# Soft-MoE / state-space macaron block: the gated tokens turned one iteration ahead, and a new order of work in the fill iterations

**Trace summary.** How to read it: one execution, slowest core, us unless ns; L and a number is a source line. 1 busy time by engine, 2 the same in 40 slices (tenths; PEclk the granted TensorE clock), 3 DMA queues, 4 the chain that set the end, 5 groups by cost and what they waited for, 6 DMA issues and landing times.

```text
span 962.9 us, 23680 instructions
## 1 busy us (share of the span) xinstructions
PE 854.1 (89%) x8469; PEld 684.0 (71%) x8469; DVE 734.3 (76%) x2153; ACT 675.9 (70%) x969; POOL 646.6 (67%) x832
## 2 busy tenths in 40 slices
PE   2589999999999999998675689999999999999997
PEld 2367778777888777887573467777777777777775
DVE  6678888888888888886454678888888888888862
ACT  2467888888888888885243477777877777777762
POOL 4757888987777777775204677777777777777640
PEclk9689999999999999999886799999999999999999
DMA  4543333345545544433891254344444434444442
GB/s 128 118 96 68 75 69 63 70 89 119 105 106 110 123 90 79 79 72 66 210 260 29 47 84 78 78 83 81 88 90 90 79 74 82 85 84 90 91 84 50
DMA packets 297553, 88.19 MB, mean 92 GB/s; under 512 B 246048, under 2 KB 297376, under 8 KB 297504
## 3 DMA queue, kind: packets, MB, share of 16 engines
q1 hardware_dynamic: 295968, 87.13, 43.8%
q10 hardware_dynamic: 1536, 0.42, 0.2%
HBM read 22.31 MB, written 4.39 MB: 28 GB/s over the span
## 4 chain that ended last, share of the span: by engine, by line
PE 66%; ACT 10%; DVE 8%; issue 5%; POOL 3%; DMA 2%; DVEq 0%; POOLq 0%; ACTq 0%; SPq 0%
PE bankP L1210 16%; PE bankS L1200 9%; PE bankA L1100 5%; ACT E_dh L727 4%; PE bankA L1103 3%; PE bankL L346 2%; PE bankL L348 2%; PE bankL L347 2%; PE bankT L1172 2%; DVE E_dl L1067 2%; PE bankL L1180 2%; PE bankT L1258 2%; ACT bankL L732 2%; PE bankS L346 2%; PE bankS L348 2%
## 5 line engine op out<-in xcount | busy, mean ns | idle before, releaser
L1210 PE MATMUL bankP<-w2s,hT 128*128 128x128 f32 x2048 | 268.2, 280 | 0.0
L1210 PEld LDWEIGHTS bankP<-w2s,hT 128*128 128x128 f32 x2048 | 246.1, 194 | 0.0
L719 ACT ACTIVATE E_c<-bankL,nrowmax,lscale 128x512 f32<-128x512 f32 x128 | 99.4, 777 | 71.1 <-DVE nrowmax L966 70.0
L727 ACT ACTIVATE E_dh<-bankL,lscale 128x512 f16<-128x512 f32 x128 | 80.9, 683 | 95.9 <-PE bankL L1180 95.9
L599 POOL TENSOR_TENSOR E_cp<-E_c,E_cp 128x1024 f16<-128x1024 f32 x64 | 136.2, 2128 | 5.1
L1067 DVE TENSOR_TENSOR E_dl<-bankL,E_dh 128x512 f16<-128x512 f32 x128 | 82.4, 685 | 33.8 <-ACT bankL L732 33.7
L964 DVE TENSOR_REDUCE rowmax<-bankL 128x1 f32<-128x512 f32 x128 | 87.4, 683 | 16.6 <-PE bankL L348 16.1
L581 POOL TENSOR_TENSOR xnp<-xn,zero 128x256 f16<-128x256 f32 x64 | 39.4, 616 | 81.7 <-issue 53.0
L712 ACT ACTIVATE hT<-bankS,hscale 128x512 f32<-128x512 f32 x128 | 84.3, 685 | 10.0 <-PE bankS L348 7.2
L589 POOL TENSOR_TENSOR turn<-zero 128x1 f32<-128x1 f32 x64 | 12.4, 194 | 116.9 <-DVE slots_n L1018 116.2
L1200 PEld LDWEIGHTS bankS<-xnp,E_dh 128*128 128x128 f16 x1024 | 62.8, 99 | 31.9 <-issue 24.3
(11 more groups left out here) (316 smaller groups left out, 2316.4 us busy)
## 6 DMA issues: line engine op xcount, KB each, us to landing
toep_early<-resp_dram SPq DMA_DIRECT2D x20, 512.0 KB, 5.3
toep_late<-resp_dram SPq DMA_DIRECT2D x12, 512.0 KB, 7.1
x<-in_L_attn_x SPq DMA_DIRECT2D x8, 512.0 KB, 5.6
out_x<-x SPq DMA_DIRECT2D x32, 128.0 KB, 2.6
xT<-xnp SPq DMA_TRANSPOSE x64, 2.6
sT<-slp SPq DMA_TRANSPOSE x64, 3.1
E_cT<-E_cp SPq DMA_TRANSPOSE x64, 4.4
raw_w<-in_L_ffn_w SPq DMA_DIRECT2D x2, 256.0 KB, 5.6
```

Source lines behind the costliest of these rows:

```text
L719: act.activation(E_c[:, t, :], bankL[:, t, :], ACT.Exp, bias=nrowmax[:, t:t + 1], scale=lscale[:, 0:1]).then_inc(Ec_s[t], 1)
L727: e = act.activation(E_dh[:, t, :], bankL[:, t, :], ACT.Exp, scale=lscale[:, 0:1])
L1210: e = pe.matmul(bankP[:, s * D:(s + 1) * D], hT[:, k, s * P:(s + 1) * P], w2s[:, k, :], start=(k == 0 and s == 0), stop=(k == HT - 1), ski ...
```

**Starting point.**

- time, median of 3 (lowest to highest): 961.97 us (961.87 to 964.65)
- profiled execution: its own time, its span: 964.85 us, 962.9 us
- TensorE (PE) busy: 854.1 us, 89%
- VectorE (DVE) busy: 734.3 us, 76%
- ScalarE (ACT) busy: 675.9 us, 70%
- GpSimd (POOL) busy: 646.6 us, 67%
- chain that ended last: PE, ACT, DVE, issue, POOL: 66%, 10%, 8%, 5%, 3%

**Task.**

```python
def ffn(x):                                   # x is LayerNorm of the stream
    xn, se = rms_norm(x, gamma_x), rms_norm(slot_embeds, gamma_slot)
    logits   = einsum('bsd,etd->bset', xn, se)
    dispatch = softmax(logits, axis=1)        # over the tokens
    slots    = einsum('bsd,bset->betd', xn, dispatch)
    processed = gelu(slots @ w1) @ w2
    combine  = softmax(logits, over all slots)
    return einsum('bnd,bsn->bsd', processed, combine)

def mixer(x):                                 # x is LayerNorm of the stream
    xn = layernorm(x) * ln_g + ln_b
    x_proj, z = split(xn @ in_w.T + in_b)
    y = long_convolution(x_proj, A_log, B, C, log_dt) * silu(z)
    return clip(y @ out_w.T + out_b + x, -10, 10)

# x: [32, 256, 128]; 512 slots; hidden width 512
x = x + 0.5 * ffn(layernorm(x))
x = x + mixer(layernorm(x))
x = x + 0.5 * ffn(layernorm(x))
```

**Patch.** TensorE transposes the gated tokens of batch i+4 in iteration i, between the projections of hidden tiles 2 and 3, and no longer at the head of iteration i+1; the copy to `mT` moves on VectorE to a place ahead of `E_dl`, and the update with the mixer's output goes ahead of `procl`. Iteration -1 dispatches batch 0 ahead of the logits and row maxima of batch 1; iteration -2 normalises between the two row maxima. Set-up work moves: the gains of the slots, the split of w1, the decay and the gains of the mixer, the scale of the input weights, and the powers on ScalarE.

```diff
@@ -571,6 +571,7 @@
             def xn_parts(base, i, par, has):
                 nxt = 1 - par
                 if has(2):
+                    pool.wait_ge(ncmax_s, i + (base + 3))
                     pool.wait_ge(Ec_s[TT - 1], i + (base + 3))
                     if has(0):
                         pool.wait_ge(EcT_s[par], turned(base, i, par))
@@ -618,6 +619,8 @@
                 if i_is(i, -3):
                     pool.wait_ge(se_floor, 1)
                     pool.tensor_tensor(sef[:, :], ms[:, :], mhalf[:, :], ALU.pow).then_inc(se_scale, 1)
+                if i_is(i, -2):
+                    w1_parts()
                 if i_is(i, 1):
                     pool.wait_ge(n2_s, 1)
                     pool.tensor_tensor(nrm[:, :], n2[:, :], mhalf[:, 0:1], ALU.pow).then_inc(nrm_s, 1)
@@ -627,9 +630,9 @@
                     pool.wait_ge(b2_s, 1)
                     pool.tensor_tensor(rf[:, :], f2[:, :], mhalf[:, 0:1], ALU.pow)
                     pool.tensor_tensor(rb[:, :], b2[:, :], mhalf[:, 0:1], ALU.pow).then_inc(rb_s, 1)
-                    w1_parts()
+                if i_is(i, -2):
                     decay()
-                if i_is(i, -2):
+                if i_is(i, -1):
                     gains()
                 if has(-1):
                     mixer_tokens(i, 1 - par, has)
@@ -654,6 +657,7 @@
             def body2(i, par, has):
                 if i_is(i, -4):
                     pool.wait_ge(z_s, NB)
+                    residual(i, has)
                     pool.wait_ge(y_s, NCH + BANKS)
                 if has(4):
                     if has(3):
@@ -662,7 +666,7 @@
                     pool.tensor_tensor(yg[:, :, :], y.rearrange("p h o c -> p h (o c)"),
                                        z[:, :, bass.ds(i + 4, 1), :].rearrange("p h o c -> p h (o c)"),
                                        ALU.mult).then_inc(yg_s, 1)
-                if has(4):
+                if has(4) and not i_is(i, -4):
                     residual(i, has)
                 slot_parts(NB, i, has)
                 ffn_scale(NB, i, par, has)
@@ -741,6 +745,8 @@
                     gelu(0, i, HORDER)
                 if has(2):
                     combine_weights(0, i, has)
+                if type(i) is int and 1 <= i < 1 + PARTS:
+                    decay_powers(i - 1)
                 if has(-2):
                     act.wait_ge(mT_ps, i - 1)
                     act.activation(mT[:, :], bankT[:, 0, :], ACT.Copy).then_inc(mT_s, 1)
@@ -756,8 +762,6 @@
                     act.activation(sig[:, :, :], uz[:, :, 1, :], ACT.Tanh, scale=0.5).then_inc(tanh_s, 1)
                 if has(0):
                     projected(0, i)
-                if type(i) is int and 1 <= i < 1 + PARTS:
-                    decay_powers(i - 1)
 
             def body2(i, par, has):
                 if has(0):
@@ -812,6 +816,9 @@
                                   gslot[:, :].unsqueeze(1).to_broadcast([P, ST, D]), ALU.mult).then_inc(se_row, 1)
                 dve.wait_ge(se_sum, 1)
                 dve.tensor_scalar(ms[:, :], ss[:, :], 1.0 / D, RMS_EPS * RMS_EPS / D, ALU.mult, ALU.max).then_inc(se_floor, 1)
+
+            def slots_gain():
+
                 link(dve.tensor_scalar(gabs[:, :], gslot[:, :], -1.0, None, ALU.mult))
                 link(dve.tensor_tensor(gabs[:, :], gabs[:, :], gslot[:, :], ALU.max))
                 link(dve.reduce_max(gmax[:, :], gabs[:, :], AX))
@@ -966,13 +973,37 @@
                 dve.tensor_scalar(nrowmax[:, t:t + 1], rowmax[:, t:t + 1], nlscale[:, 0:1], SHIFT, ALU.mult, ALU.add)\
                    .then_inc(nrmax_s[t], 1)
 
+            def normalise_slots(base, i):
+
+                dve.wait_ge(slots_ps, i + (base + 2))
+                dve.reciprocal(rslot[:, :, :], slot_ps[:, :, :, 0]).then_inc(rslot_s, 1)
+                dve.wait_ge(rslot_s, i + (base + 2))
+                dve.tensor_tensor(slots_n[:, :, :].rearrange("p (a s) d -> p a s d", a=2), slot_ps[:, :, :, 1:D + 1],
+                                  rslot[:, :, :].unsqueeze(3).to_broadcast([P, 2, 2, D]), ALU.mult)\
+                   .then_inc(slots_s, 1)
+
+            def normalise(base, i, nxt, has):
+
+                dve.wait_ge(scale_s, i + (base + 4))
+                if has(2):
+                    dve.wait_ge(xnp_s, i + (base + 3))
+                for t in range(TT):
+                    e = dve.tensor_scalar(xn[:, t, 0:D].unsqueeze(1), tile((i + 3) * TT + t),
+                                          mean_var[:, nxt, t, 0:1], scale_x[:, nxt, t:t + 1],
+                                          ALU.subtract, ALU.mult)
+                e.then_inc(xn_s, 1)
+
             def ffn_body(base, i, par, has):
                 first = base == 0
                 nxt = 1 - par
                 side = not first and has(3)
                 if side:
-                    dve.wait_ge(ygT_ps, i + 4)
-                    dve.tensor_copy(mT[:, 0:SEQ], bankT[:, 0, 0:SEQ]).then_inc(ygT_s, 1)
+                    dve.wait_ge(resb_s, i + 4)
+                    dve.wait_ge(o_ps, i + 4)
+                    dve.tensor_tensor(upd[:, :, :], bankT[:, 1, 0:SEQ].rearrange("p (h d) -> p h d", h=2),
+                                      resb[:, :, :], ALU.add).then_inc(upd_s, 1)
+                    dve.wait_ge(upd_s, i + 4)
+                    dve.tensor_scalar(updc[:, :, :], upd[:, :, :], CLIP, -CLIP, ALU.min, ALU.max).then_inc(updc_s, 1)
                 if has(-1):
                     dve.wait_ge(proch_s, i + base)
                     dve.tensor_tensor(procl[:, :, :], bankP[:, :].rearrange("p (s d) -> p s d", d=D),
@@ -994,12 +1025,6 @@
                 if first and i_is(i, -3):
                     slots_set_up()
                 if side:
-                    dve.wait_ge(resb_s, i + 4)
-                    dve.wait_ge(o_ps, i + 4)
-                    dve.tensor_tensor(upd[:, :, :], bankT[:, 1, 0:SEQ].rearrange("p (h d) -> p h d", h=2),
-                                      resb[:, :, :], ALU.add).then_inc(upd_s, 1)
-                    dve.wait_ge(upd_s, i + 4)
-                    dve.tensor_scalar(updc[:, :, :], upd[:, :, :], CLIP, -CLIP, ALU.min, ALU.max).then_inc(updc_s, 1)
                     dve.wait_ge(updc_s, i + 4)
                     dve.tensor_tensor(tile((i + 3) * TT, TT), tile((i + 3) * TT, TT), updc[:, :, :], ALU.add)\
                        .then_inc(mixed, 1)
@@ -1009,19 +1034,16 @@
                     dve.wait_ge(bn_s, i + (NB + 4))
                     dve.memset(pause[:, :], 0.0)
                     variance(base, i, nxt)
+                if i_is(i, -1):
+                    normalise_slots(base, i)
                 if has(2):
                     row_maxima(base, i, 0)
-                if has(1):
-                    dve.wait_ge(slots_ps, i + (base + 2))
-                    dve.reciprocal(rslot[:, :, :], slot_ps[:, :, :, 0]).then_inc(rslot_s, 1)
-                    dve.wait_ge(rslot_s, i + (base + 2))
-                    dve.tensor_tensor(slots_n[:, :, :].rearrange("p (a s) d -> p a s d", a=2), slot_ps[:, :, :, 1:D + 1],
-                                      rslot[:, :, :].unsqueeze(3).to_broadcast([P, 2, 2, D]), ALU.mult)\
-                       .then_inc(slots_s, 1)
+                if i_is(i, -2):
+                    normalise(base, i, nxt, has)
+                if has(1) and not i_is(i, -1):
+                    normalise_slots(base, i)
                 if has(2):
                     row_maxima(base, i, 1)
-                if first and i_is(i, 1):
-                    in_scale()
                 if has(2):
                     dve.wait_ge(LT_ps, i + (base + 3))
                     dve.reduce_max(colmax[:, :], LT, AX).then_inc(cmax_s, 1)
@@ -1035,16 +1057,10 @@
                 if first and has(-1):
                     update_x(base, i)
                     dve.wait_ge(x_s, i)
-                if has(3):
-                    dve.wait_ge(scale_s, i + (base + 4))
-                    if has(2):
-                        dve.wait_ge(xnp_s, i + (base + 3))
-                    for t in range(TT):
-                        e = dve.tensor_scalar(xn[:, t, 0:D].unsqueeze(1), tile((i + 3) * TT + t),
-                                              mean_var[:, nxt, t, 0:1], scale_x[:, nxt, t:t + 1],
-                                              ALU.subtract, ALU.mult)
-                    e.then_inc(xn_s, 1)
+                if has(3) and not i_is(i, -2):
+                    normalise(base, i, nxt, has)
                 if first and i_is(i, -3):
+                    slots_gain()
                     slots_scale()
                 if not first and has(-1):
                     update_x(base, i)
@@ -1053,12 +1069,17 @@
                     dve.wait_ge(mbn_s, i)
                     dve.memset(pause[:, :], 0.0)
                     mixer_variance(i, nxt, has)
+                if first and i_is(i, 1):
+                    in_scale()
                 if first and i_is(i, -2):
                     in_bias()
```

(45 more changed lines are left out.)

**Forecast.** The prediction took TensorE as the bound in the second feed-forward loop, with one recurring wait for VectorE's copy. Its terms summed as 962 - 22 + 3 - 5 - 3 - 3 = 932 us, range 921 to 946.

**After the run.** Change in run time: -2.2%.

The changed kernel takes 941.73 us (median of 4; 940.68 to 942.10) against 962.23 us before (median of 4): ratio 0.978, 95% interval 0.9762 to 0.9798. The forecast was 932 us.

What follows compares the result with a forecast made beforehand.

Steps and rivals of the forecast that it cites:

- The wait of TensorE's projection for VectorE's copy of the turned tokens goes: Second feed-forward loop: turning a batch an iteration ahead and copying ahead of E_dl removes 28 waits, minus 22 us.
- What comes back in the loop: Second feed-forward loop: procl, now behind upd and the clip, frees its bank later; 0.1 us per iteration, plus 3 us.
- other way out: Second loop: VectorE becomes the bound, 28 iterations each grow 0.25 us, fills unimproved, 969 us; chance of slower 0.03.
- First fill: Start of first feed-forward: dispatch first and gains later save 5 of 8.53 us of TensorE waits for xT and sT.
- moving in_scale: Iteration 1, first fill: putting in_scale behind the column maxima on VectorE removes a 3.43 us wait, minus 3 us.
- Second fill: Start of second feed-forward: same dispatch order without set-up work gives about half of the 5 us, minus 3 us.

**Why the prediction was right in its direction and too large by a third.**

The forecast was 932 us, 30 us less than before; measured were 20.5 us less. The main cause of the gain is that TensorE's 28 waits for the copy of the turned tokens, 22.1 us, are gone; the main cause of the shortfall is that the clip of the mixer's update, in its new place, takes 0.95 us instead of 0.30, and 28 waits of 17.0 us come back behind it. In batches 0 to 28 of the second feed-forward 7.6 us were gained (362.1 to 354.5 us), where the forecast had 19. That the total came as near as it did is partly luck: two gains that the forecast did not contain, 5.3 us at the ends of the loops and 2.5 us in the first feed-forward, made up for much of the miss. Without these 7.8 us the time would have been about 949.5 us, an estimate from the two traces, and above the forecast's range of 921 to 946 us. The steps:

**The wait of TensorE's projection for VectorE's copy of the turned tokens goes (forecast -22 us): it went.** Transposing the gated tokens an iteration ahead and copying them in idle time of VectorE removed all 28 waits, 22.1 us in the trace.

**What comes back in the loop (forecast +3 us): this is the term that was mis-sized.** The forecast was that `procl`, the step that frees the projection's bank for the last hidden tile, would come late by 0.1 us per iteration, as it now stands behind the update and the clip. 28 new waits of that tile for `procl` came, 17.0 us, about 0.6 us each, and the loop's period fell only from 12.9 to 12.6 us. The operation and the bank were the right ones; what the 0.1 us left out is that the clip grows. In its new place it starts while GpSimd subtracts E_cp (2.13 us), the second fp16 part of the combine weights, and it takes 0.95 us: it ends at 701.15 us, just behind GpSimd at 701.00. Two runs showed it. With the order kept and the clip's input in PSUM, it took 0.42 us inside the same subtraction, the 17.0 us of waits were gone, the period was 12.1 us and the time 925.3 us instead of 941.7. With `procl` moved ahead of the update again the waits went too, the period was 12.0 us and the time 923.0 us. In both, batches 0 to 28 took 23 to 25 us less than before the change. So the turn an iteration ahead is worth in the loop the 22 us that were forecast or a little more, and the new place of the update gave 15 to 17 us of it back. The forecast's other way out, that VectorE becomes the bound of the loop, fell with the last of these runs: VectorE did the same work in the shorter period.

The Trainium skill, "SBUF — State Buffer", section "Who interferes with whom", says that such VectorE work (a `tensor_scalar` in a two-port mode, or, against a GpSimd operation that reads SBUF, one with two inputs in SBUF) shares a port pair with GpSimd, which goes to whichever comes first for a whole instruction: "the other **fully blocks** (not throttle)". This trace agrees: the clip, which started 1.33 us after the subtraction had, ended at 701.15 us, the subtraction at 701.00. The Trainium skill, "VectorE: DVE Perf Modes", section "Why PSUM operands drop a tier", says that an operand in PSUM rules the two-port mode out; the clip read from PSUM agrees, with 0.42 us inside the subtraction.

**The ends of both loops: not in the forecast, about -5 us.** The diff also makes GpSimd wait for the column maxima before it works on E_c. In most iterations this costs nothing: with that wait taken out, no other interval inside the two loops changed. In the one iteration of each feed-forward that has maxima but no batch to normalise, GpSimd used to run beside VectorE's last two steps on the maxima, which then took 1.18 and 2.03 us on four elements per partition instead of 0.36 and 0.16, and TensorE waited for them, 1.6 and 2.1 us. With that one wait taken out of the changed kernel both intervals grew again, by 1.8 and 3.2 us, and the time was 946.7 us. In the second the granted clock also fell, to 0.55 and 0.60 in the 4 us behind TensorE's wait, near the lower level of 1.2 GHz.

**First fill (forecast -5 us for dispatching batch 0 first with the gains later, and -3 us for moving in_scale, the scaling of the mixer's input weights): half right.** Dispatching batch 0 first and putting off the gains brought the hidden layer of batch 0 forward by 7.3 us. But the gains, about 6.5 us of GpSimd, now stand ahead of the split of batch 1's slots, and TensorE waits 3.71 us for these; that is read from the trace, and no run moved the gains back. The 3 us for moving in_scale were wrong: the column maxima came sooner, but the scaled bias came later, and TensorE waited 3.75 us for that; with in_scale back in its old place the kernel took 941.3 us in one run, the same. Up to batch 2 the first feed-forward gains 8.4 - 4.2 = 4.2 us, and 4.1 and 6.3 us in two other traces with the same code in this part. The forecast had 8 us. TensorE's clock may have a share in this, which no run separates: from the first hidden tile of batch 0 to the copy of its projection it took 13.7 us before at a mean granted clock of 0.82, and 12.6 us after at 0.90. From batch 2 to 10 the first feed-forward gains 2.5 us more, a stretch that the forecast left out; TensorE's waits there fell from 6.1 to 2.9 us, as 5.2 us of waits for ScalarE's hidden tiles went. The diff moves ScalarE's powers within these iterations, but no run separates that.

**Second fill (forecast -3 us for the same order of dispatch): about right in size.** The stretch from the first loop's end to the second feed-forward's first batch, the convolution included, is 4.9 us shorter. Up to the last product of the convolution it takes 66 to 67 us in all six traces, so the gain lies in the fill: from there to the copy of the first projection it is 48.0 us before and 43.3 us after, and 43.4 to 45.7 us in the four other runs, 2 to 5 us less. Which of the moves in this fill did it was not tested.

**What to carry to other kernels.**

Before moving a VectorE operation, look at what GpSimd does in the stretch it moves to: here a clip of 0.30 us became one of 0.95 us beside a GpSimd subtraction, and the forecast, which did not count this, put 3 us where 15 to 17 us were lost. A short operation on a chain that TensorE waits for was protected in three ways here: put behind what TensorE needs (941.7 to 923.0 us), given an input in PSUM (941.7 to 925.3 us), or, at the ends of the loops, kept clear of GpSimd by one semaphore (946.7 to 941.7 us). And set-up work that is moved off one wait must be followed to the next consumer: a wait of 3.20 us for batch 0's slots was followed by one of 3.71 us for batch 1's, and one of 3.43 us for the column maxima by one of 3.75 us for the bias.

**What was not expected of the hardware.**

A very small VectorE operation was held for as long as a GpSimd operation lasted: two steps on 128 x 4 elements took 1.18 and 2.03 us beside GpSimd's cast and subtraction (1.04 and 2.12 us), 0.36 and 0.16 us without them. Operations with one input in SBUF and the other in PSUM were not held: the update took 0.41 us inside GpSimd's subtraction and 0.42 us behind it, and `procl` 0.68 us in either place.
